# Decoder kernel, middle phase: one over the root of three norms as a power on GpSimd in place of a logarithm and an exponential on ScalarE, with the order of all turns of that phase written anew

## The chip, the cores and the metric

The kernel runs on one core of one Trainium2 chip. The metric is device time in microseconds (us), the median of three runs. The engines of the core are called by their short names: PE (TensorE, matrix products; its weight loads are PEld), DVE (VectorE), ACT (ScalarE), POOL (GpSimd) and SP (SyncE, which here only issues transfers).

## The reference

Eight sequences of 128 tokens with 128 channels go through a decoder of four layers with three sublayers each. Every sublayer is followed by a layer norm of the sum of its input and its output:

```python
def _layernorm(x, axis=-1, eps=1e-05):
    m = jnp.mean(x, axis=axis, keepdims=True)
    v = jnp.var(x, axis=axis, keepdims=True)
    return (x - m) / jnp.sqrt(v + eps)
...
    x = _layernorm(x + _L1_ffn_ref(x, L1_ffn_clip_x, L1_ffn_clip_down, L1_ffn_w_gate, L1_ffn_w_up, L1_ffn_w_down), axis=-1)
    x = _layernorm(x + _L2_attn_ref(x, L2_attn_Wq, L2_attn_Wk, L2_attn_Wv, L2_attn_Wg, L2_attn_Wo, L2_attn_g_norm_w), axis=-1)
    x = _layernorm(x + _L2_xattn_ref(x, ctx_768, mask_BxS_bf1, mask_BxS2_bf1, L2_xattn_Wq, L2_xattn_Wk, L2_xattn_Wv, ...
```

The middle phase holds the second half of L1_ffn (the down product of a quantized gated network), the norm behind it, L2_attn (retention with rotary angles, four heads, a gate), the norm behind that, and the first half of L2_xattn:

```python
        scores = jnp.einsum('bthd,bghd->bhtg', Q, K) / np.sqrt(DH).astype(np.float32)
        scores = jnp.where(vision_mask[:, None, None, :], scores, -jnp.inf)
        topv, topi = jax.lax.top_k(scores, K_TOP)
        probs = jax.nn.softmax(topv, axis=-1)
...
        attn_mean = attn.mean(axis=1)
        V = x_vision @ Wv
        c_t = jnp.einsum('btg,bgd->btd', attn_mean, V)
        c_t = c_t * text_mask[..., None]
        x = layernorm(x_text, g_norm_in, b_norm_in)
        scale_in, shift_in = jnp.split(c_t @ W_film_in + b_film_in, 2, axis=-1)
        x = x * (1.0 + mod_gate * scale_in) + mod_gate * shift_in
        y = s4d(x, log_dt, A_re, A_im, C_re, C_im, D_skip)
```

## The kernel before

The program is a row of blocks with a barrier of all engines between them. Block A (to about 306 us) holds the first five sublayers, block B (to about 325 us) the up products of L1_ffn, **block C, the middle phase (326 to about 464 us)**, what is named above, then comes a short block with the long convolution of s4d (466 to 484 us), and block E the rest.

In block C each of the eight sequences (numbers 0 to 7) is a program of steps. Four slots of memory exist, so sequences 0 to 3 run first (the first wave) and sequence 4 takes slot 0 over as soon as sequence 0 is done, and so on (the second wave). A step is named by its sublayer and its work; `l2a.rot:5` stands here for that step of sequence 5. Each engine runs its own steps of all four slots in one fixed order, which is written out by hand: `TURNS["C"][engine]` is a string in which each character is one turn of that slot. `in_turns` plays it. Letters a to d are turns of a filler, the keys and values of a later attention (`K.k0`, `K.k1`, `K.v0`, `K.v1`, `K.t0`, `K.t1`: matrix products on PE (L649, transposes L664), copies on ACT), which only need a free bank of PSUM (for this the step `l2x.scaled` of the same sequence must be done). Each step waits by semaphore for the steps that it reads from, so an engine whose next step is not ready stands still, whatever else would be ready.

The steps of one sequence in block C, in order, with the lines that the rows below show:

- `l1f.r1, r2, r3` (DVE, L1129 to L1137), `l1f.down` (PE, L1124), `l1f.y` (DVE, L1141);
- norm `n1f.`: `stats`, `aggr` (DVE, L505, L508), `lnv`, `rstd` (ACT, both through the helper line L463, on a 128x1 tile), `x` (DVE, L519), `xT` (PE, L474), `xTc` (ACT);
- `l2a.`: `qk`, `vg` (PE, L1154, L1159), `cos`, `sin` (DVE), `rot`, `qheads` (POOL, L1222, L1254), `vgc`, `expg`, `lng`, `sig` (ACT), `gn`, `gw` (POOL), `scores` (PE, L1162), `decayed` (DVE, L1230), `o` (PE), `sq` (ACT), `ms` (DVE), `lnms`, `rms` (ACT), `on`, `og` (DVE), `ogT` (PE), `ogTc` (ACT), `wo` (PE), `y` (DVE, L1245);
- norm `n2a.`, built as `n1f.`;
- `l2x.`: `qk`, `v`, `scores` (PE), `qc`, `kc`, `vc` (ACT), `scaled` (DVE, L1343), then a third norm `l2x.` (`stats`, `aggr` on DVE, `lnv`, `rstd` on ACT, `x1` on POOL, L1395), four rounds of `top` and `cut` (DVE, MAX8 L1350 and MATCH_REPLACE8 L1356: the 32 largest of 77 scores for four heads), `nmax`, `exp` (ACT), `rest` (ACT, behind `cut3`), `picked` (POOL, L1400), `sum`, `rsum`, `rmean` (DVE, L1361 to L1368), `diag` (POOL, L1406), `meanT` (PE, L1291), `meanTc` (ACT), `film` (PE, L1298), `filmc`, `outc` (ACT), `mod0`, `mod` (DVE, L1373, L1377), and a transfer by SP.

In block E the norms already go another way: the list `POWERS` names them, DVE adds epsilon (`vare`, L512) and POOL raises to the power of -0.5 (`rstd`, L490), both on a 128x1 tile.

The helper `act_fn` loads ACT's table of logarithm and exponential ahead of the first such function in a block (L461).

Of the kernel before, what the change touches and what calls it, by code (L numbers as in the profile page):

```python
# [87 lines left out]
    },  # L88
    "C": {
        "pool":  # L90
            "0001212011223333001212003132123300001122121233303011220031321233",
        "act":
            "000112210200031310112020223111202323130302301133002120110203010222ab3a31c1ba31c133b23c22a0cb2ababd13"
            "33302d00ddc1d231cd1002200010103223312000111130322223010112023201030231310000a312a2311321a2223b1111ba"
            "22b22ba303bab33331333032001321122333",
        "dve":
            "0101021202010130212323120011220333301020133112002023011132123232000001010303231031212202012121210201"
            "0332133231313210320203030300101301212123232001112221203330311322003333100201033121221110000321202302"
            "0303110112212203230312132121020102331332313132132323030333112233",
        "sp":  # L100
            "0011223300112233",
        "pe":
            "0120010212031021231320301312302001011231223a2bacba3cb33c3acbababd0d0ddc1d210cd2001023031201213201023"
            "1320301012032a31a112a1223b23babbabab333300121233",
    },
    "E": {
        "pool":
# [76 lines left out]

POWERS = ("l2yn.", "l2ym.", "n2x.", "n2f.", "n3a.", "n3x.", "n3f.")


def st_rstd(p):  # L190
    return f"dve:{p}stats dve:{p}aggr".split() + ([f"dve:{p}vare", f"pool:{p}rstd"] if p in POWERS
                                                  else [f"act:{p}lnv", f"act:{p}rstd"])
# [62 lines left out]
def st_film():  # L255
    top = [f"dve:l2x.{n}{r}" for r in range(TOP_K // 8) for n in ("top", "cut")]
    return ["pe:l2x.qk", "pe:l2x.v", "act:l2x.qc", "act:l2x.kc", "pe:l2x.scores", "act:l2x.vc", "dve:l2x.scaled",
            "dve:l2x.stats", "dve:l2x.aggr", "act:l2x.lnv", "act:l2x.rstd",
            "pool:l2x.ones", "pool:l2x.x1", top[0], "act:l2x.nmax", "act:l2x.exp", *top[1:],
            *"""act:l2x.rest pool:l2x.picked  # L260
            dve:l2x.sum dve:l2x.rsum dve:l2x.rmean pool:l2x.diag pe:l2x.meanT act:l2x.meanTc
            pe:l2x.film act:l2x.filmc act:l2x.outc dve:l2x.mod0 dve:l2x.mod
            sp:l2x.moved0 sp:l2x.moved1""".split()]
# [139 lines left out]
def build(nc, dram, out, taps_dram):  # L403
    with ExitStack() as ctx:
# [38 lines left out]
        def wk(s, a, n, rows=128):  # L443
            return M.work[0:rows, s % 4, a:a + n]
# [1599 lines left out]
        E = Events(sems, st_ffn_up())  # L2044
        with nc.Block() as block:
# [415 lines left out]
```

## Time and profile before

| | |
|---|---|
| median of 3 runs | 665.55 us (664.12 to 666.99) |
| the profiled execution's own time | 663.31 us |
| its span, first to last instruction | 661.50 us |
| busy over the span | PE 562.0 us (85%), DVE 465.4 (70%), ACT 424.7 (64%), POOL 230.6 (35%) |
| mean granted clock of TensorE | 0.932 of 2.4 GHz |

The span is 1.81 us shorter than the execution's own time, and that execution is 2.24 us below the median. The clock column of the profile says what share of the full clock PE was granted: 1.00 is 2.4 GHz, 0.50 is 1.2 GHz.

### The profile page before, as it was taken

The page shows a single profiled execution, that of the slowest core. Times are in us where ns is not written, and L with a number is a line of the kernel's source. Part 1 is how long each engine was busy: PE and PEld are TensorE (multiplying, and loading weights), DVE is VectorE, ACT ScalarE, POOL GpSimd, SP SyncE. Part 2 cuts the span into 40 slices and gives each one's busy share as a digit, 9 for nine tenths or more (in the row PEclk, how much of TensorE's full clock was granted, in tenths as well). Part 3 has the DMA queues.
Part 4 walks back from the last instruction along what each step waited for, and adds up shares of the span by engine and source line. Part 5 has one row for each costly group of instructions (what it writes and reads, how often), then busy time and mean ns, then how long its engine had stood idle before and what let it go on. Part 6 is the DMA issues. An engine that isn't in the chain of part 4 may idle for free. (4 is left out here: it accounts for less than half of the span.)

```text
span 661.5 us, 12785 instructions
## 1 busy us (share of the span) xinstructions
PE 562.0 (85%) x4031; PEld 456.8 (69%) x4031; DVE 465.4 (70%) x2085; ACT 424.7 (64%) x1413; POOL 230.6 (35%) x363
## 2 busy tenths in 40 slices
PE   4897887998998999987789789976689998599985
PEld 4894875986995889866766676743675776456854
DVE  3978887978328558585758968896168468875587
ACT  4579356798689468984258755864168536466463
POOL 0128992416004200060044235423044334634362
PEclk9899998999999999999889959967899999699996
DMA  8800000000000000003590000000000000000000
GB/s 299 305 1 0 2 0 1 9 2 1 1 1 0 1 1 1 2 1 116 147 203 13 1 4 7 1 1 6 6 2 0 1 1 1 16 1 1 1 1 16
DMA packets 19927, 19.55 MB, mean 30 GB/s; under 512 B 3122, under 2 KB 16530, under 8 KB 19860
## 3 DMA queue, kind: packets, MB, share of 16 engines
q1 hardware_dynamic: 19812, 18.61, 10.0%
q8 instruction: 32, 0.52, 0.3%
q14 instruction: 35, 0.29, 0.1%
q0 software_dynamic: 48, 0.13, 0.0%
HBM read 17.82 MB, written 0.65 MB: 28 GB/s over the span
## 5 line engine op out<-in xcount | busy, mean ns | idle before, releaser
L463 ACT ACTIVATE work<-ps 128x512 f32<-128x512 f32 (+6 forms) x360 | 162.8, 493 | 103.2 <-PE ps L734 15.0
L649 PE MATMUL ps<-ctx_all,early 96*128 96x154 f32 x512 | 72.8, 295 | 1.8 <-ACT early L463 1.7
L649 PEld LDWEIGHTS ps<-ctx_all,early 96*128 96x128 f32 x512 | 68.7, 190 | 3.3 <-issue 2.0
L803 POOL TENSOR_TENSOR xb<-xs_all,late 128x128 f32<-128x128 f32 x32 | 13.7, 431 | 129.1 <-DVE xs_all L519 129.1
L519 DVE TENSOR_SCALAR xs_all<-y,stat 128x128 f32<-128x128 f32 x96 | 37.2, 389 | 29.8 <-ACT stat L463 19.6
L463 ACT ACTIVATE work<-ps,small 128x77 f32<-128x77 f32 (+1 forms) x208 | 54.4, 447 | 4.1 <-DVE small L776 2.4
L1890 POOL TENSOR_TENSOR late<-late 128x256 f32<-128x256 f32 x64 | 44.3, 730 | 30.7 <-DVE taps L1829 16.3
L490 POOL TENSOR_TENSOR stat<-stat,eps 128x1 f32<-128x1 f32 x56 | 30.9, 556 | 65.5 <-DVE stat L512 65.1
L720 PE MATMUL ps<-work,x_all 128*128 128x308 f32 x128 | 42.3, 449 | 9.8 <-ACT work L463 8.3
L776 DVE TENSOR_REDUCE small<-ps 128x4 f32<-128x308 f32 x80 | 37.0, 471 | 8.5 <-PE ps L720 7.7
L463 ACT ACTIVATE x_all<-ps 128x128 f32<-128x128 f32 x88 | 25.1, 296 | 27.6 <-PE ps L474 27.5
L463 ACT ACTIVATE early<-ps 128x308 f32<-128x308 f32 (+3 forms) x66 | 29.6, 477 | 19.9 <-PE ps L649 8.3
L743 PE MATMUL ps<-work 128*128 128x128 f32 (+1 forms) x320 | 39.0, 277 | 3.6 <-ACT work L463 3.6
L743 PEld LDWEIGHTS ps<-work 128*128 128x128 f32 (+1 forms) x320 | 37.0, 191 | 6.4 <-ACT work L463 6.4
L813 POOL TENSOR_TENSOR work<-work,small 128x308 f32<-128x308 f32 x48 | 33.0, 700 | 19.2 <-DVE small L788 18.3
L720 PEld LDWEIGHTS ps<-work,x_all 128*128 128x128 f32 x128 | 21.4, 189 | 25.9 <-ACT work L463 19.2
L474 PE MATMUL ps<-late,xs_all 128*128 128x128 f32 x88 | 26.3, 303 | 10.8 <-DVE xs_all L519 10.6
L505 DVE BATCH_NORM_STATS2 stat<-y 128x6 f32<-128x128 f32 x112 | 32.3, 291 | 1.6
L474 PEld LDWEIGHTS ps<-late,xs_all 128*128 128x128 f32 x88 | 13.1, 148 | 22.8 <-DVE xs_all L519 18.5
L649 PE MATMUL ps<-ctx_all,late 96*128 96x154 f32 x128 | 23.4, 323 | 5.1 <-DVE work L1343 2.0
L463 ACT ACTIVATE work<-ps,late 128x128 f32<-128x128 f32 (+1 forms) x80 | 22.6, 368 | 7.8 <-PE ps L474 4.7
L1356 DVE MATCH_REPLACE8 work<-small,work 128x77 f32<-128x77 f32 x128 | 27.0, 222 | 0.0
(389 smaller groups left out, 1581.9 us busy)
## 6 DMA issues: line engine op xcount, KB each, us to landing
early<-taps_by_channel SPq DMA_DIRECT2D x2, 2048.0 KB, 18.4
late<-in_l2f_gate SPq DMA_DIRECT2D x1, 640.0 KB, 4.1
late<-in_l2f_up SPq DMA_DIRECT2D x1, 640.0 KB, 5.2
late<-in_l2f_down SPq DMA_DIRECT2D x1, 640.0 KB, 6.4
x_all<-in_xT SPq DMA_DIRECT2D x1, 512.0 KB, 4.1
early<-in_l0x_wqT SPq DMA_DIRECT2D x1, 512.0 KB, 5.3
early<-in_l0x_wo SPq DMA_DIRECT2D x1, 512.0 KB, 7.0
xs_all<-in_xS SPq DMA_DIRECT2D x1, 512.0 KB, 8.0
```

Source lines behind the costliest of these rows:

```text
L463: return nc.scalar.activation(out, src, func, **kw)
L474: tr(norm_at(s, p), M.xs[s] if z is None else z, ident).then_inc(*E.done(p + "xT", s))
L490: G.tensor_tensor(M.stat[s][:, 9:10], M.stat[s][:, 8:9], M.eps[:, 3:4], ALU.pow)\
L505: V.bn_stats(M.stat[s][:, 0:6], src).then_inc(*E.done(p + "stats", s))
L519: V.tensor_scalar(M.xs[s] if z is None else z, M.y[s][:, :], M.stat[s][:, 6:7], M.stat[s][:, 9:10], ALU.subtract, ALU.mult).then_inc(*E.do ...
L649: last = mm(piece_at(s, heads)[:, i * 2 * SK:(i + 1) * 2 * SK], W[p + name][:, (h + i) * 128:(h + i) * 128 + 128], ctx_pair, start=True, s ...
L720: mm(flat(s, 204 + k * 4 * SK, 4 * SK), M.x[s][:, :], keys_of(p, s, g)[:, k * 4 * SK:(k + 1) * 4 * SK], start=True, stop=True)\
L743: last = mm(Bk(s)[:, 384:512], probsT_of(p, s, g)[0:n, j * 128:j * 128 + 128], values_of(p, s)[0:n, (5 * g + j) * 128:(5 * g + j) * 128 + ...
L776: V.tensor_reduce(sm(s, 32 * g + 4 * k, 4), four(flat(s, 204, GK), k), AX, ALU.max, negate=True)\
L813: G.tensor_tensor(pr, pr, bc(sm(s, 32 * g + 16 + 4 * k, 4).rearrange("p (h k) -> p h k", k=1), [128, 4, SK]), ALU.mult).then_inc(*E.done(f ...
L1356: last = V.match_replace(wk(s, 692 + h * SK, SK), sm(s, 8 * h if r == 0 else 32 + 16 + 8 * (h % 4), 8), wk(s, (692 if r else 384) + h * SK ...
L1890: part = G.tensor_tensor(prod[a % 2][:, j:j + 2, :], z_all[:, a % 2 * 8 + j:a % 2 * 8 + j + 2, :], bc(u, [128, 2, 128]), ALU.mult)
```

## The change

Three names are added to `POWERS`, so in block C the three norms of all eight sequences lose `lnv` and `rstd` on ACT (48 instructions) and gain `vare` on DVE (24) and `rstd` on POOL (24). Where the power of a norm stands in POOL's program is written down by two calls and one more in `film_pool`. The five strings of block C that set the order are replaced, except SP's; the order of PE's 148 turns changes too, although none of its steps does. The line numbers of the changed kernel are one lower in most of the file.

```diff
 "C": {
     "pool":
-            "0001212011223333001212003132123300001122121233303011220031321233",
+            "0120011002231122033313000211123022103331223031002011011223220331330002111232203313012233",
...
     "pe":
-            "0120010212031021231320301312302001011231223a2bacba3cb33c3acbababd0d0ddc1d210cd2001023031201213201023"
+            "0120130101202012102032313100203201311a1ab2a3b232b2ababcabc3c33c3d0d0d1d1cdc0d22100321013012012312020"
...
-POWERS = ("l2yn.", "l2ym.", "n2x.", "n2f.", "n3a.", "n3x.", "n3f.")
+POWERS = ("n1f.", "n2a.", "l2x.", "l2yn.", "l2ym.", "n2x.", "n2f.", "n3a.", "n3x.", "n3f.")
...
     return ["pe:l2x.qk", "pe:l2x.v", "act:l2x.qc", "act:l2x.kc", "pe:l2x.scores", "act:l2x.vc", "dve:l2x.scaled",
-            "dve:l2x.stats", "dve:l2x.aggr", "act:l2x.lnv", "act:l2x.rstd",
-            "pool:l2x.ones", "pool:l2x.x1", top[0], "act:l2x.nmax", "act:l2x.exp", *top[1:],
+            "pool:l2x.ones", *st_rstd("l2x."),
+            "pool:l2x.x1", top[0], "act:l2x.nmax", "act:l2x.exp", *top[1:],
...
             G.memset(wk(s, 1386, 128, KP), 1.0).then_inc(*E.done("l2x.ones", s))
+            yield from power_pool(pool, E, s, "l2x.")
             yield E.rank("l2x.x1")
...
                 def program(s):
+                    yield from power_pool(pool, E, s, "n1f.")
                     yield from ret_pool(pool, E, s)
+                    yield from power_pool(pool, E, s, "n2a.")
                     yield from film_pool(pool, E, s)
```

The order is shown at three places.

First, ACT at the start of block C, before the change. The `stat` rows are `n1f.lnv` and `n1f.rstd`, `x_all<-ps` is `n1f.xTc`, the 128x512 row is `l2a.vgc`.

```order
393 L463 ACTIVATE late<-ps 96x4x128 x4
394 L461 ACT_TABLE_LOAD
395 L463 ACTIVATE stat<-stat,eps 128x1
396 L463 ACTIVATE stat<-stat 128x1
397 L463 ACTIVATE x_all<-ps 128x128
398 L463 ACTIVATE stat<-stat,eps 128x1
399 L463 ACTIVATE stat<-stat 128x1
```

The same place in the changed kernel, where 397, 399 and 401 are `expg:0`, `lng:0` and (first of two) `sig:0`, and 400 is `n1f.xTc:2`.

```order
393 L462 ACTIVATE late<-ps 96x4x128 x4
394 L462 ACTIVATE x_all<-ps 128x128 x2
395 L462 ACTIVATE work<-ps 128x512
396 L460 ACT_TABLE_LOAD
397 L462 ACTIVATE work<-work 128x256
398 L462 ACTIVATE work<-ps 128x512
399 L462 ACTIVATE work<-work,eps 128x256
400 L462 ACTIVATE x_all<-ps 128x128
```

The table load has moved from ahead of the first `n1f.lnv` to behind `l2a.vgc:0`, with `n1f.xTc:2` behind it.

Second, DVE around the norm `n2a.` of sequence 7, before. Row 959 is `l2a.y:7`, 961 and 963 are its `stats` and `aggr`, 966 is `n2a.x:7`; the MAX and MATCH_REPLACE rows are rounds of sequences 4 to 6.

```order
959 L1245 TENSOR_TENSOR y<-ps,xs_all 128x128
960 L1356 MATCH_REPLACE work<-small,work 128x77 x4
961 L505 BN_STATS stat<-y 128x6
962 L1356 MATCH_REPLACE work<-small,work 128x77 x4
963 L508 BN_AGGR stat<-stat 128x2
964 L1350 MAX small<-work 128x8 x8
965 L1356 MATCH_REPLACE work<-small,work 128x77 x4
966 L519 TENSOR_SCALAR xs_all<-y,stat 128x128
```

The same place in the changed kernel: 981 is `l2a.y:7`, 986 its `vare`, 988 `n2a.x:7`; 984 and one of the two in 985 belong to the third norm of sequence 6.

```order
981 L1244 TENSOR_TENSOR y<-ps,xs_all 128x128
982 L1349 MAX small<-work 128x8 x4
983 L504 BN_STATS stat<-y 128x6
984 L504 BN_STATS stat<-xs_all 128x6
985 L507 BN_AGGR stat<-stat 128x2 x2
986 L511 TENSOR_SCALAR stat<-stat 128x1
987 L1355 MATCH_REPLACE work<-small,work 128x77 x4
988 L518 TENSOR_SCALAR xs_all<-y,stat 128x128
```

Between `aggr:7` and `x:7` stood two `top` and one `cut`; now there is one `cut` between `vare:7` and `x:7`, and the rounds behind them come later.

Third, DVE at the end of block C, before. Row 994 is `l2x.cut3:7`, 996 to 998 are `sum:7`, `rsum:7`, `rmean:7`, and the pairs L1373, L1377 are `mod0` and `mod` of sequences 4 (993, 995) to 7.

```order
991 L1368 TENSOR_SCALAR small<-small,late 128x4
992 L1350 MAX small<-work 128x8 x4
993 L1373 TENSOR_TENSOR work<-work 128x128
994 L1356 MATCH_REPLACE work<-small,work 128x77 x4
995 L1377 TENSOR_TENSOR carried<-work 128x128
996 L1361 TENSOR_REDUCE small<-work 128x4
997 L1364 RECIPROCAL small<-small 128x4
998 L1368 TENSOR_SCALAR small<-small,late 128x4
999 L1373 TENSOR_TENSOR work<-work 128x128
1000 L1377 TENSOR_TENSOR carried<-work 128x128
```

The same place in the changed kernel, where 1015 is `cut3:7`, 1016 is `sum:6`, 1021 and 1022 are `mod0:5` and `mod:5`, and 1023 is `sum:7`.

```order
1015 L1355 MATCH_REPLACE work<-small,work 128x77 x4
1016 L1360 TENSOR_REDUCE small<-work 128x4
1017 L1372 TENSOR_TENSOR work<-work 128x128
1018 L1363 RECIPROCAL small<-small 128x4
1019 L1376 TENSOR_TENSOR carried<-work 128x128
1020 L1367 TENSOR_SCALAR small<-small,late 128x4
1021 L1372 TENSOR_TENSOR work<-work 128x128
1022 L1376 TENSOR_TENSOR carried<-work 128x128
1023 L1360 TENSOR_REDUCE small<-work 128x4
1024 L1363 RECIPROCAL small<-small 128x4
```

`sum:6`, `mod0:4`, `rsum:6` and `rmean:6` now stand behind the last `cut`, and `sum:7` stands behind `mod0:5` and `mod:5`.

Between the waves PE's order changes as well. Before, behind `l2x.scaled:3`, it was k0:3, meanT:0, k1:3, film:0, v0:3, v1:3, t0:2, meanT:1, t0:3, meanT:2, film:1, `l1f.down:4`. Now it is k0:3, meanT:0, k1:3, film:0, v0:3, meanT:1, v1:3, film:1, t0:2, t0:3, t1:2, `l1f.down:4`, t1:3, meanT:2. At the end PE's last steps were meanT:4, film:4, meanT:5, meanT:6, film:5, film:6, meanT:7, film:7; now meanT and film alternate for each of 4 to 7.

## Rows read from the trace of the kernel before

**Rows 1.** Engines by stretch; columns PE, PEld, DVE, ACT, POOL busy us (instructions), clock, DMA, GB/s

```profile
326.00:466.00 140.00, 114.52 (x589) 82.94 (x597) 107.91 (x590) 88.60 (x316) 49.45 (x65) 0.82 0.18 33
...
396.00:432.00 36.00, 33.66 (x194) 23.64 (x192) 31.21 (x132) 27.01 (x100) 17.07 (x23) 1.00 0.02 4
432.00:454.00 22.00, 14.54 (x48) 8.91 (x49) 20.57 (x156) 12.03 (x46) 7.34 (x9) 0.57 0.00 1
```

**Rows 2.** Groups by form, block C: busy us, mean ns, idle before

```profile
L463 ACT ACTIVATE stat<-stat,eps 128x1 f32<-128x1 f32 x24 | 7.1, 296 | 3.1 <-DVE stat L508 3.0
...
L1230 DVE TENSOR_TENSOR work<-ps,late 128x512 f32<-128x512 f32 x8 | 5.5, 685 | 0.8 <-PE ps L1162 0.7
...
L463 ACT ACTIVATE stat<-stat 128x1 f32<-128x1 f32 x24 | 4.9, 202 | 0.3
```

**Rows 3.** Waits of DVE in block C: us in total, times, longest

```profile
DVE xs_all L519 <- ACT stat L463: 5.1, 8, 1.3
```

**Rows 4.** The two new operations, in block E: ns min/median/max

```profile
L512 DVE TENSOR_SCALAR stat<-stat x56: 127/146/155, 486.5 to 657.6; 128x1 f32<-128x1 f32 x56
```

**Rows 5.** The power on POOL in block E, and who waited for it

```profile
L490 POOL TENSOR_TENSOR stat<-stat,eps x56: 537/548/638, 486.7 to 657.9; 128x1 f32<-128x1 f32 x56
...
  DVE xs_all L519: 9.1, 21
```

**Rows 6.** Timeline at the start of block C: start, us, engine

```profile
333.96 1.28 ACT L461 ACT_TABLE_LOAD   x1 [0.72 <-DVE stat L508]
...
335.81 0.35 DVE L519 TENSOR_SCALAR xs_all<-y,stat 128x128 f32<-128x128 f32 x1 [1.32 <-ACT stat L463]
```

**Rows 7.** Timeline around the norm n2a. of sequence 7

```profile
434.55 0.17 DVE L508 BATCH_NORM_AGGREGATE stat<-stat 128x2 f32<-128x6 f32 x1
...
436.28 1.09 ACT L463 ACTIVATE work<-work,small 128x77 f32<-128x77 f32 x4
...
437.46 0.84 POOL L1400 TENSOR_TENSOR work<-work 128x308 f32<-128x308 f32 x1 [3.92 <-ACT work L463]
...
437.50 0.88 DVE L519 TENSOR_SCALAR xs_all<-y,stat 128x128 f32<-128x128 f32 x1 [0.85 <-ACT stat L463]
```

**Rows 8.** Timeline of block E: two powers on POOL, an x on DVE

```profile
567.97 1.06 POOL L490 TENSOR_TENSOR stat<-stat,eps 128x1 f32<-128x1 f32 x2 [3.90 <-DVE stat L512]
...
568.55 0.35 DVE L519 TENSOR_SCALAR xs_all<-y,stat 128x128 f32<-128x128 f32 x1 [0.31 <-POOL stat L490]
```

**Rows 9.** Timeline between the waves

```profile
379.15 1.39 PE L649 MATMUL ps<-ctx_all,late 96*128 96x154 f32 x4 [1.98 <-DVE work L1343]
...
390.33 1.91 PE L1291 MATMUL ps<-work 128*77 128x128 f32 x8
...
395.34 0.83 PE L1124 MATMUL ps<-late,work 128*128 128x128 f32 x6
...
396.21 0.29 DVE L1141 TENSOR_TENSOR y<-ps,xs_all 128x128 f32<-128x128 f32 x1 [5.10 <-PE ps L1124]
397.79 0.35 DVE L519 TENSOR_SCALAR xs_all<-y,stat 128x128 f32<-128x128 f32 x1
```

**Rows 10.** Timeline of DVE before the last cut

```profile
449.86 0.47 DVE L1361 TENSOR_REDUCE small<-work 128x4 f32<-128x308 f32 x1 [0.58 <-POOL work L1400]
450.25 0.22 DVE L1368 TENSOR_SCALAR small<-small,late 128x4 f32<-128x4 f32 x1
...
452.61 0.85 DVE L1373 TENSOR_TENSOR work<-work 128x128 f32<-128x128 f32 x1
```

**Rows 11.** Timeline of the tail of block C

```profile
454.33 1.11 ACT L463 ACTIVATE work<-work,small 128x77 f32<-128x77 f32 x4 [0.32 <-DVE work L1356]
...
458.57 1.10 PE L1291 MATMUL ps<-work 128*77 128x128 f32 x8 [1.20 <-POOL work L1406]
...
460.03 1.13 PE L1298 MATMUL ps<-work 78*128 78x512 f32 x2 [0.36 <-ACT work L463]
...
462.01 0.29 DVE L1377 TENSOR_TENSOR carried<-work 128x128 f32<-128x128 f32 x1
```

More of the change, by code:

```diff
@@ L90 @@
         "pool":
-            "0001212011223333001212003132123300001122121233303011220031321233",
+            "0120011002231122033313000211123022103331223031002011011223220331330002111232203313012233",
         "act":
-            "000112210200031310112020223111202323130302301133002120110203010222ab3a31c1ba31c133b23c22a0cb2ababd13"
-            "33302d00ddc1d231cd1002200010103223312000111130322223010112023201030231310000a312a2311321a2223b1111ba"
-            "22b22ba303bab33331333032001321122333",
+            "0100102011100022102121321223033002301311301a30ab2a3b1221b2ababcab0c3c3321c23d033d002d1d11cdcd3222031"
+            "000033121011001101222123222030032303131101a30a3b2ab2212b1a3babab322330313302001311222333",
         "dve":
-            "0101021202010130212323120011220333301020133112002023011132123232000001010303231031212202012121210201"
-            "0332133231313210320203030300101301212123232001112221203330311322003333100201033121221110000321202302"
-            "0303110112212203230312132121020102331332313132132323030333112233",
+            "0101012302010101210313222223300311302201003120101002330212111132002020030201312310110101313032301321"
+            "2122120202033232331312132303030203021231010101033302121212120012222112330330312230303131132000020313"
+            "1212113002020202030211010113130121313232313220202123321303320303131213233320202113332233",
         "sp":
@@ L102 @@
         "pe":
-            "0120010212031021231320301312302001011231223a2bacba3cb33c3acbababd0d0ddc1d210cd2001023031201213201023"
-            "1320301012032a31a112a1223b23babbabab333300121233",
+            "0120130101202012102032313100203201311a1ab2a3b232b2ababcabc3c33c3d0d0d1d1cdc0d22100321013012012312020"
+            "13231030023012311a1a2bab22b23ab3abab333300112233",
     },
```

## The prediction

> **What bounds the kernel now.** I read the engines by stretch first. Block C takes 140 of the 661.5 us, and no engine is full in it: PE 114.5, DVE 107.9, ACT 88.6, POOL 49.4 [rows 1]. The whole hides two limits that take turns. In 396 to 432 PE is busy 33.7 of 36 us at the full clock, and the others wait for it; in 432 to 454 DVE is busy 20.6 of 22 us with its rounds of `top` and `cut`, PE 14.5, and PE's granted clock is 0.57 on average, so mostly the lower level, 1.2 GHz [rows 1]. The first wave has the same shape. ACT, which is relieved, is the bound of neither. Second I read DVE's waits: 5.1 us in 8 waits end with ACT's `rstd` [rows 3]. Third, the timeline at the places where a wait ends late: the start, the place between the waves, the norm `n2a.` of sequence 7, and the tail. The chain that ended last is of no help in block C, since barriers close it. It is the path through these four places that is costed below.
>
> **What is removed and added.** ACT loses 24 operations of 0.296 us and 24 of 0.202: 7.1 + 4.9 = 12.0 us of its 88.6 [rows 1, 2]. DVE gains 24 `vare` of 0.146 us, 3.5 us by their length [rows 4]. POOL gains 24 powers of 0.548: 13.2 us on 49.4, so 62.6 of 140, not a bound [rows 1, 5]. A lone norm gets longer, not shorter: 0.146 + 0.548 = 0.69 against 0.296 + 0.202 = 0.50. What can be gained is therefore queueing on ACT, and what the new order makes of it. An upper bound for the first is the 5.1 us of waits; the lower bound is 0, since in block E, where the norms go the new way, x still waited 9.1 us in 21 waits for the power [rows 3, 5].
>
> **Start, 0.** The first `n1f.rstd` comes late because ACT loads its table in front of it, 1.28 us, and DVE stands 1.32 us before `n1f.x:0` [rows 6]. The power needs no table: `x:0` can start when stats, `vare` and power are through, 0.9 us sooner (1.28 + 0.50 - 0.69 = 1.09 at most). But the load is still needed, by `expg:0`, and `n1f.xTc:2` is now queued behind it. PE wants `xTc:2` for `l2a.qk:2`, in a stretch in which PE has nothing else to do. So 0.9 us are won and up to 1.28 paid. PE has one more `l1f.down` behind it by then (0.83, [rows 9]), which makes up the difference; I take 0, with -1.1 and +1.3 as bounds. The load is 1.28 us in the row, with the next ACT operation right behind. The Trainium skill (ScalarE: Activation LUTs, What ACT_TABLE_LOAD costs) states about 1.28 us for the load and 1.38 more for a drain, 2.66 in all; by it the start would be an estimated 1.4 us worse, but this trace shows no such drain, so the row decides.
>
> **Between the waves, -0.3.** PE runs at 1.2 GHz from `K.k0:3` on, which waited for `scaled:3` until 379.15, and DVE stands 5.10 us until `l1f.down:4` is done and `l1f.y:4` starts at 396.21 [rows 9]. Now `meanT:2` is behind `down:4`. At this clock a `meanT` takes 1.91 [rows 9], less some overlap; a `t1:2` comes in; I take 1.2 us earlier for `y:4`. But `sum:3` now stands ahead of `n1f.x:4`, and it needs `cut3:3`, `rest:3` (1.1 us on ACT, as [rows 11], now behind t1:3) and `picked:3` (0.84 on POOL, as [rows 7]), and the power of sequence 4 (0.55) is behind `picked:3` on POOL. Counted from `down:4` that puts `x:4` at about 398.3 instead of 397.79 [rows 9], 0.5 later, with one `l1f.down` (0.83) more already done. Net -0.3.
>
> **The rounds of the second wave, -3.4.** From `scaled:4` to `cut3:7` DVE sets the pace. Here I count:
>
> - the wait of `n2a.x:7`. Its `aggr` is at 434.55, but on ACT `l2x.rest:4` (1.09) slipped in between `lnv` and `rstd`, so DVE stood 0.85 [rows 7]. In the new order only `cut2:5` is between `vare:7` and `x:7`, about 0.8 us, longer than a power of 0.55 [rows 5], and POOL has only an `x1` ahead. -0.85;
> - `x:7` then took 0.88 instead of the usual 0.35, as POOL's `picked:4` ran at the time [rows 7, 9]. Now `picked:4` comes after the third norms of 6. -0.53;
> - `sum:6` waited 0.58 for POOL [rows 10]. It is now behind `cut3:7`. -0.58;
> - `sum:6`, `rsum:6`, `rmean:6` and `mod0:4` move behind the last `cut`: 0.47, about 0.16, 0.22 and 0.85 [rows 10], with overlaps of some 0.08 each 1.4 us. -1.4;
> - `decayed:7` (0.69) and `n2a.x:5` (0.35) are now ahead of `scaled:4`, where DVE had time: DVE is busy 31.2 of 36 us [rows 1, 2, 9]. -0.9 with overlap;
> - six `vare` are new in it, 6 x 0.146 [rows 4]. +0.9.
>
> Sum: -0.85 - 0.53 - 0.58 - 1.4 - 0.9 + 0.9 = -3.4 (rounded). PE's order does not take this back: up to `l2x.scores:4` it has only one `l2a.scores` more. The other 18 `vare` (2.6 us) I cost at 0: they lie where DVE waits for PE, 4.8 of 36 us idle in 396 to 432 [rows 1]. Were that cover gone, it would be +2.6.
>
> **Tail, +1.5.** From the last `cut` to the end of the block are 8.0 us (`rest:7` at 454.33, last `mod` from 462.01 to 462.30) [rows 11]. They are one chain: `rest`, `picked`, `sum`, `diag`, `meanT`, `film`, `filmc`, `mod`. With `cut3:7` 3.4 us sooner PE is what is late: `rest:7` is queued on ACT behind `meanTc:5`, which needs meanT:4, film:4 and meanT:5 at 1.2 GHz, and `sum:7` on DVE behind `mod:5`, which needs `film:5`. From the durations at the lower level I get `meanTc:5` 1.4 us after `cut3:7`, and 0.1 more from `film:5`. Bounds: 0, if PE's clock is full by then, and +4.8 (third rival).
>
> **Sum.** 0 - 0.3 - 3.4 + 0 + 1.5 = -2.2. Against the profiled execution this is 663.31 - 2.2 = 661.1 (span 659.3); against the median of the three runs, 2.24 us above that execution, 665.55 - 2.2 = **663.3 us**. A change of 0.5% (3.3 us) is about what a measurement of this kernel can tell from none.
>
> **Rivals.**
>
> 1. PE keeps 2.4 GHz between the waves, or gets it back sooner. The clock fell after PE had waited for ACT and then 1.98 us for `scaled:3` [rows 9]; the new order puts those K turns elsewhere. PE's work up to `down:4` then shrinks from 15 us to under 9, the wait of 5.10 us goes but for what DVE itself needs, some 3.8 us more. -2.2 - 3.8: 659.5. Against it: DVE reaches `scaled:3` no sooner, so PE idles there as before. 0.20.
> 2. Nothing comes out: the rounds finish sooner, but PE-bound stretches and the 18 `vare` pay it back (-3.4 - 0.3 + 1.5 + 2.2): 665.5. For it speaks that PE is 94% busy in 396 to 432 [rows 1]. 0.20.
> 3. Slower: the tail at 1.2 GHz. If PE never leaves the lower level there, film:5, meanT:6, film:6, meanT:7 and film:7 stand in one row behind `meanTc:5`, each 0.7 to 0.8 longer than the 1.10 and 1.13 of [rows 11], as 1.91 in [rows 9]. The tail takes 12.8 instead of 8.0: -3.4 - 0.3 + 4.8 = +1.1, 666.7. It decides from a tail 3.7 us longer on. 0.12.
> 4. The start stalls: `xTc:2` costs its full 1.28 behind the table load and nothing is made up: 664.6. 0.10.
> 5. The small power holds DVE up. An x that meets a POOL operation of 308 columns took 0.88 [rows 7], but one that started under the second of two powers took 0.35, the plain time [rows 8]. If powers held it as well, perhaps four x in a row of powers would lose 0.5 each: 665.3. 0.05. The Trainium skill (SBUF — State Buffer, Who interferes with whom) says that the port pair is an exclusive lock for the whole instruction, which speaks for this rival; by that rule, rows 7 agree and rows 8 do not.
>
> The forecast has 0.33.
>
> **How the numbers follow.** Faster by over 0.5% means under 662.2: nearly all of rival 1 and a third of the forecast's own spread (661 to 665.5): 0.33. Slower by over 0.5%, over 668.9: the upper part of rival 3, and orders that interlock worse than I can follow: 0.10. Within: 0.57. The range reaches from rival 1 to rival 3: 659.5 to 667.5. The likeliest case's own range is 661.3 to 665.3.
>
> **What the profile would show.** ACT's 128x1 `stat` rows gone from block C; the table load behind `vgc:0`, and PE waiting under 1.3 us before `qk:2`. `l1f.y:4` still waits 3 to 5 us for PE, at a clock of 0.5 (rival 1 wrong). `n2a.x:7` starts with no wait, plain length. The last `cut` ends about 3.7 us sooner than 454.3 and the block about 2.2 sooner than 462.3. Wrong would be: another late `rstd`, now on POOL behind an operation that itself waits; or a tail of over 11 us.

## The result, and the profile after

| | median | runs | against the kernel before |
|---|---|---|---|
| kernel before | 667.06 us (662.96 to 669.91) | 22 | |
| changed kernel | 662.29 us (658.95 to 665.70) | 22 | ratio 0.9941, interval 0.9923 to 0.9960 |
| changed kernel, measured once more | 662.38 us (659.61 to 665.45) | 12 | 0.9990, interval 0.9963 to 1.0016 (before: 663.55, 17 runs) |

The ratios and their intervals are taken over the fast executions and are not the quotients of the two medians. The first measurement shows a gain of 0.6%, clear of no change; the second shows 0.1%, and its interval holds no change. The changed kernel's median is 662.3 us against the 663.3 forecast, but from a kernel before that measured 667.06 here: the medians lie 4.8 us apart in the first measurement and 1.2 in the second, where 2.2 was forecast. The spread of single executions, 7 us, is larger than the effect, and the medians of the kernel before differ by 3.5 us between the two measurements. So the document argues mostly from the traces. In them a step's place is counted from the first `l1f.r1:0` of block C, which takes the barriers and blocks ahead out of it. That count is sharp: in the two profiled executions of the changed kernel every key step up to `l2x.cut3:7`, 118 us on, lies within 0.02 us of the other.

The profiled execution of the changed kernel took 663.81 us with a span of 662.0, no less than the one of before. Block C nevertheless ran 3.35 us shorter (129.83 us from `r1:0` to the last `mod`, before 133.18); 3.44 us were lost ahead of it, in code that is the same. The engines by stretch:

```profile
326.00:466.00 140.00, 110.62 (x596) 77.84 (x602) 111.49 (x619) 82.48 (x270) 62.28 (x89) 0.88 0.18 33
396.00:432.00 36.00, 33.35 (x193) 24.24 (x194) 30.23 (x134) 23.46 (x79) 20.26 (x30) 1.00 0.01 3
432.00:454.00 22.00, 13.16 (x39) 6.93 (x38) 19.45 (x155) 11.38 (x42) 9.94 (x13) 0.59 0.01 3
```

Beside [rows 1]: ACT is 6.1 us less busy (7.0 between block C's first `r1:0` and last `mod`), not the 12.0 of the 48 durations that went: ACT starts its next operation some 0.1 us before the last one's end, so durations add up to more than busy time. POOL is 12.8 us busier. The groups by form (columns as in [rows 2]), the new operations:

```profile
L489 POOL TENSOR_TENSOR stat<-stat,eps 128x1 f32<-128x1 f32 x24 | 13.5, 562 | 22.3 <-DVE stat L511 22.1
...
L511 DVE TENSOR_SCALAR stat<-stat 128x1 f32<-128x1 f32 x24 | 3.4, 143 | 0.2
```

They cost what block E's rows said: 0.562 and 0.143 us, against 0.548 and 0.146 [rows 4, 5]. At the start the table load now stands behind `vgc:0`, and TensorE waits for `xTc:2` ahead of `l2a.qk:2` (timeline of ACT, then one row of PE):

```profile
342.34 0.60 ACT L462 ACTIVATE work<-ps 128x512 f32<-128x512 f32 x1 [3.24 <-PE ps L1158]
342.95 1.28 ACT L460 ACT_TABLE_LOAD   x1
344.25 0.42 ACT L462 ACTIVATE work<-work 128x256 f32<-128x256 f32 x1
...
345.77 1.16 PE L1153 MATMUL ps<-x_all,late 128*128 128x128 f32 x8 [0.87 <-ACT x_all L462]
```

DVE's waits in block C (us in total, times, longest), beside [rows 3]:

```profile
DVE work L1372 <- ACT work L462: 8.6, 4, 2.9
...
DVE xs_all L518 <- POOL stat L489: 2.7, 3, 1.4
...
DVE y L1244 <- PE ps L1176: 0.6, 1, 0.6
...
DVE y L1140 <- PE ps L1123: 0.2, 1, 0.2
```

Waits for `rstd` fell from 5.1 us in 8 to 2.7 in 3, and the 5.10 us of `l1f.y:4` are gone (the 0.2 us at L1140 are all that is left at that line). The largest is now that of `l2x.mod0` (L1372), mostly in the tail. TensorE between the waves (timeline; compare [rows 9]):

```profile
380.54 0.79 PE L648 MATMUL ps<-ctx_all,late 96*128 96x154 f32 x4 [1.72 <-DVE work L1342]
...
386.04 1.10 PE L1290 MATMUL ps<-work 128*77 128x128 f32 x8
387.68 0.79 PE L648 MATMUL ps<-ctx_all,late 96*128 96x154 f32 x4 [0.55 <-ACT early L462]
388.31 1.02 PE L1297 MATMUL ps<-work 78*128 78x512 f32 x2
...
391.22 0.91 PE L1123 MATMUL ps<-late,work 128*128 128x128 f32 x6 [0.32 <-DVE work L1136]
```

`K.k0:3` to `l1f.down:4` is 10.7 us here, 16.2 before. The clock granted over 379 to 392 is 0.87; before it was 0.55 over 379 to 396. And TensorE in the tail (compare [rows 11]):

```profile
445.33 1.99 PE L1290 MATMUL ps<-work 128*77 128x128 f32 x8 [6.39 <-POOL work L1406]
447.68 2.08 PE L1297 MATMUL ps<-work 78*128 78x512 f32 x2 [0.36 <-ACT work L462]
449.55 1.92 PE L1290 MATMUL ps<-work 128*77 128x128 f32 x8
...
457.84 1.91 PE L1290 MATMUL ps<-work 128*77 128x128 f32 x8
460.12 1.13 PE L1297 MATMUL ps<-work 78*128 78x512 f32 x2 [0.36 <-ACT work L462]
```

After 6.39 us without work, `meanT:4` to `meanT:7` run in one row at 1.2 GHz (1.9 to 2.1 us each, where [rows 11] have 1.10 and 1.13); `film:7` alone is at 2.4 GHz again. In the second profile `film:7` too is at 1.2 GHz (2.07 us), and block C takes 130.77 us.

### The profile page after: what moved, and what is told of

It reads as the page before. It is cut to its first block and busy times, and to the rows that moved or that the text cites. A ratio compares the mean times of both kernels' runs of the same rounds, so it can differ in the third digit from the quotient of the medians.

```text
span 662.0 us, 12785 instructions
## 1 busy us (share of the span) xinstructions
PE 562.0 (85%) x4031; PEld 454.2 (69%) x4031; DVE 466.1 (70%) x2109; ACT 418.6 (63%) x1365; POOL 243.9 (37%) x387
## 5 line engine op out<-in xcount | busy, mean ns | idle before, releaser
L489 POOL TENSOR_TENSOR stat<-stat,eps 128x1 f32<-128x1 f32 x80 | 44.5, 559 | 88.1 <-DVE stat L511 87.5
L742 PE MATMUL ps<-work 128*128 128x128 f32 (+1 forms) x320 | 40.5, 284 | 3.6 <-ACT work L462 3.6
L742 PEld LDWEIGHTS ps<-work 128*128 128x128 f32 (+1 forms) x320 | 38.5, 198 | 6.6 <-ACT work L462 6.6
L462 ACT ACTIVATE late<-ps,small 128x77 f32<-128x77 f32 x96 | 26.6, 584 | 0.5 <-DVE small L775 0.5
L648 PEld LDWEIGHTS ps<-ctx_all,late 96*128 96x128 f32 x128 | 18.8, 195 | 11.3 <-ACT early L462 5.3
```

Source lines behind the costliest of these rows:

```text
L462: return nc.scalar.activation(out, src, func, **kw)
L489: G.tensor_tensor(M.stat[s][:, 9:10], M.stat[s][:, 8:9], M.eps[:, 3:4], ALU.pow)\
L648: last = mm(piece_at(s, heads)[:, i * 2 * SK:(i + 1) * 2 * SK], W[p + name][:, (h + i) * 128:(h + i) * 128 + 128], ctx_pair, start=True, s ...
L742: last = mm(Bk(s)[:, 384:512], probsT_of(p, s, g)[0:n, j * 128:j * 128 + 128], values_of(p, s)[0:n, (5 * g + j) * 128:(5 * g + j) * 128 + ...
```

## The experiments

The theory after reading: the layout brought the gain, the power little. Its rival: the relief of ScalarE brought it. This table holds what all runs say of block C, from one profile each; end of the step, in us behind the first `l1f.r1:0`, and how long `film:7` took (1.13 us at 2.4 GHz, 2.08 at 1.2):

| run | scaled:0 | cut3:3 | n1f.x:4 | scaled:4 | cut3:7 | last mod | film:7 |
|---|---|---|---|---|---|---|---|
| before | 31.25 | 61.99 | 69.02 | 92.04 | 125.17 | 133.18 | 1.13 |
| changed | 28.66 | 59.75 | 63.32 | 88.24 | 117.92 | 129.83 | 1.13 |
| changed, second profile | 28.66 | 59.74 | 63.32 | 88.24 | 117.92 | 130.77 | 2.07 |
| e1, order alone | 28.24 | 59.65 | 63.17 | 88.32 | 118.31 | 130.22 | 1.12 |
| e2, power alone | 29.24 | 60.29 | 66.80 | 90.92 | 123.60 | 131.61 | 1.13 |
| e4, before, PE kept busy | 30.43 | 60.90 | 66.80 | 89.84 | 123.24 | 133.04 | 2.07 |
| e8, before, eight steps moved | 30.42 | 61.17 | 64.92 | 95.00 | 128.09 | 136.10 | 1.12 |
| e3, changed without `vare` | 28.34 | 59.21 | 62.92 | 87.61 | 117.10 | 129.95 | 2.08 |
| e7, changed, table first | 27.67 | 58.75 | 62.63 | 87.32 | 116.99 | 129.85 | 2.07 |
| e5, changed, tail busy | 28.66 | 59.72 | 63.30 | 88.22 | 117.91 | 129.91 | 2.08 |
| e6, changed, tail order | 28.66 | 59.74 | 63.32 | 88.23 | 119.39 | 130.48 | 2.08 |
| e9, table first and tail busy | 27.67 | 58.75 | 62.63 | 87.32 | 116.99 | 126.04 | 1.12 |

Two things must be known to read it. First, e4 and e8 keep the order of before at the start, and yet stand 0.82 us ahead of it at `scaled:0`. The profile of before had `l1f.y:0` 0.89 later than every other run; its granted clock over the first 3.8 us was 0.50, and 0.83 in e4. So 0.8 of each difference to the row "before" is that one execution's, and before is better put at 132.4 in all. That is an estimate: it takes the 0.82 us to last to the end.

Second, `film:7` is the last matmul, and its level alone is worth 0.94 us at the last `mod`: the two profiles of the changed kernel differ by nothing else. So ends are to be compared between rows with the same level of `film:7`. The columns up to `cut3:7` are free of this.

**e1, the order alone.** The kernel before, with the new strings; `lnv` and `rstd` turns put back into ScalarE's.

```diff
# the kernel before, TensorE's string
 "C": {
     "pe":
-            "0120010212031021231320301312302001011231223a2bacba3cb33c3acbababd0d0ddc1d210cd2001023031201213201023"
+            "0120130101202012102032313100203201311a1ab2a3b232b2ababcabc3c33c3d0d0d1d1cdc0d22100321013012012312020"
...
```

> The new order of block C on all four engines, but the three norms stay a logarithm and an exponential on ScalarE (put into its order at the place where the aggregate is done by the trace of the changed kernel); no additions of eps on VectorE, no powers on Pool. Theory 1, the layout brings the gain (the turns between the waves keep TensorE busy, its clock comes back early and the wait of l1f.y:4 goes; the second wave's rounds lie closer): about 3 us less than the kernel before, ratio 0.994 to 0.997. Theory 2, the power brings it (48 short ScalarE steps gone from the chains): within 1 us of the kernel before or slower, ratio 0.999 to 1.006, with l2x.scaled:0 at the place of the kernel before (29 us after block C's first l1f.r1) or later.

(The kernel before is at 31.25 us at `scaled:0`, not at the 29 that this text gives it.) Measured: 664.10 us against 666.15, ratio 0.9980 (0.9949 to 1.0010), between the figures of the two theories. The medians do not decide; the table does. With the norms still on ScalarE block C has everything that the changed kernel has, to 0.4 us: 130.22, with `film:7` at the same level. Even the early start is there, and DVE's waits for `rstd` fall as far without any power (5.1 us in 8 before):

```profile
DVE xs_all L519 <- ACT stat L463: 2.9, 4, 1.1
```

**e2, the power alone.** The changed kernel with the strings of before, the new turns put in where the statistics are done.

```diff
# the changed kernel, order of the kernel before
     "pool":
-            "0120011002231122033313000211123022103331223031002011011223220331330002111232203313012233",
+            "0120001213201122333031200012131220033132123030102001122312120333100302111222300331321233",
...
```

> The three norms as an addition of eps on VectorE and a power on Pool, in the order of the kernel before (the 48 ScalarE turns taken out, the additions put right behind the aggregates, the powers into Pool's order where the addition is done by the trace of the kernel before). Theory 1, the layout brings the gain: ratio 0.998 to 1.002, TensorE still at 1.2 GHz for some 17 us between the waves and l1f.y:4 still waiting 4 to 5 us. Theory 2, the power brings it: ratio 0.993 to 0.997, l2x.scaled:0 2 us or more earlier than before and the gap handed on to the last cut.

Measured: 664.39 against 666.15, 0.9972 (0.9940 to 1.0005), again between the figures of the two theories. In block C 131.61, so 0.8 us less than before put at 132.4. `l1f.y:4` still waits:

```profile
394.00 0.29 DVE L1140 TENSOR_TENSOR y<-ps,xs_all 128x128 f32<-128x128 f32 x1 [4.29 <-PE ps L1123]
```

and with ScalarE relieved in the old order, x still waited, now for POOL:

```profile
DVE xs_all L518 <- POOL stat L489: 4.6, 7, 1.6
```

The layout brings 2.2 of block C's 2.5 us, the power alone 0.8, and 0.4 on top of the layout; these four rows have the same level at `film:7`. Up to `cut3:7` it is 6.0 of 6.4 us for the layout, 0.75 for the power alone and 0.4 on top.

**e4, is it the clock that makes the 5.10 us?**

```diff
# the kernel before; l2x.vc:0 has read the bank
+        def idle_pe(pe, E, groups):
+            for s, n in groups:
+                yield
+                pe.wait_ge(*E.after("l2x.vc", s))
+                for _ in range(n):
+                    mm(Bk(s)[:, 256:384], ident, ident, start=True, stop=True)
...
+                E.in_turns(pe, TURNS["C"]["pe"], program, idle_pe(pe, E, [(0, 3), (0, 7)]), keys=keys)
```

> The kernel before, with 10 matmuls of the identity with itself (128 columns each, into a free stretch of PSUM) on TensorE in the two gaps ahead of K.t0:0 (3 of them) and K.k0:3 (7). Nothing else changes. Theory 1, TensorE's idle stretches ahead of 377 us made its clock fall to 1.2 GHz and the half clock made the 5.10 us wait of l1f.y:4: the clock stays up for most of 377 to 394, l1f.down:4 comes 4 to 6 us earlier, the wait shrinks below 2 us; 2 us of it are given back ahead of the second wave, so 2 to 3 us less in all, ratio 0.995 to 0.998. Rival, the clock falls anyway, or the wait is set by what stands ahead of l1f.down:4 and not by the clock: ratio 0.999 to 1.003.

Measured: 665.37 against 666.15, 0.9989 (0.9958 to 1.0021). The clock did stay up until 387 (engines by stretch):

```profile
377.20:387.00 9.80, 6.55 (x38) 4.65 (x38) 9.08 (x72) 6.43 (x25) 3.64 (x5) 1.00 0.01 2
387.00:393.80 6.80, 5.79 (x25) 5.44 (x26) 4.97 (x33) 2.30 (x5) 2.12 (x2) 0.50 0.03 7
```

but then it fell, behind gaps in which TensorE had nothing to do:

```profile
384.83 1.12 PE L1305 MATMUL ps<-work 78*128 78x512 f32 x2 [2.11 <-ACT work L463]
386.14 0.79 PE L649 MATMUL ps<-ctx_all,late 96*128 96x154 f32 x4 [0.18 <-ACT early L463]
387.45 1.40 PE L649 MATMUL ps<-ctx_all,late 96*128 96x154 f32 x4 [0.52 <-ACT early L463]
389.41 1.08 PE L664 MATMUL ps<-late,early 128*128 128x128 f32 x4 [0.56 <-issue]
```

`film:0` waits 2.11 us for ScalarE, and `l1f.y:4` still 3.97 us, only 1.4 earlier. So the half clock up to 387 was a part, not the cause; what a full clock over the whole stretch would bring is not measured. From `K.k0:3` to `l1f.down:4` are still 14.8 us. Of the 4.1 more than in the changed kernel, about 1.4 are `meanT:2`, which there stands behind `down:4`, and 2.2 are gaps (3.4 us here, 1.2 there, where `meanT:1` fills one); the rest is the stretch at 1.2 GHz. Up to `cut3:7` e4 is 1.1 us ahead of before, and at the last `mod` 0.7 behind it, since its `meanT:7` and `film:7` ran at 1.2 GHz (1.93 and 2.07 us, before 1.10 and 1.13).

**e8, is it the place of `down:4`?** Eight steps of sequence 4 are moved forward and nothing else: three on TensorE, `n1f.aggr:4` and `n1f.x:4` on VectorE, `n1f.lnv:4`, `n1f.rstd:4` and `n1f.xTc:4` on ScalarE.

```diff
# the kernel before, TensorE: l1f.down:4, n1f.xT:4, l2a.qk:4
-            "0120010212031021231320301312302001011231223a2bacba3cb33c3acbababd0d0ddc1d210cd2001023031201213201023"
+            "0120010212031021231320301312302001011231223a2bacba3cb33c3acbababd0d0ddc01d2100cd21023031201213201023"
...
```

> The kernel before with four steps of sequence 4 moved forward between the waves, and nothing else: TensorE l1f.down:4 ahead of l2x.meanT:1 (it stood behind l2x.film:1), n1f.xT:4 and l2a.qk:4 ahead of K.t1:2; VectorE n1f.aggr:4 and n1f.x:4 ahead of l2x.mod0:1; ScalarE n1f.lnv:4 and n1f.rstd:4 ahead of K.t0:3. No dummy matmuls, norms on ScalarE. The run with dummy matmuls kept TensorE at 2.4 GHz until 387 us and moved l1f.y:4 only 1.4 us. Theory A, the 5.10 us wait of l1f.y:4 is set by the place of l1f.down:4 in TensorE's order: the wait falls below 1.5 us, n1f.x:4 comes 3 to 5 us earlier, and 1 to 3 us of it reach block C's last mod: ratio 0.995 to 0.999. Theory B, the half clock sets it: n1f.x:4 less than 1.5 us earlier and the end unmoved, 0.999 to 1.002.

Measured: 668.83 against 665.31, 1.0041 (1.0008 to 1.0075): slower than either theory had it. The wait shrank to 0.97 us as theory A said, and `x:4` came 3.3 us sooner (4.10 less the 0.82); but it was not passed on, and a new row of waits followed (timeline of DVE, then of TensorE):

```profile
396.34 0.29 DVE L1141 TENSOR_TENSOR y<-ps,xs_all 128x128 f32<-128x128 f32 x1 [0.97 <-PE ps L1124]
398.77 0.34 DVE L519 TENSOR_SCALAR xs_all<-y,stat 128x128 f32<-128x128 f32 x1 [1.60 <-ACT stat L463]
402.03 0.69 DVE L1373 TENSOR_TENSOR work<-work 128x128 f32<-128x128 f32 x1 [2.91 <-ACT work L463]
```

```profile
406.72 1.52 PE L1124 MATMUL ps<-late,work 128*128 128x128 f32 x6 [1.76 <-DVE work L1137]
408.04 1.92 PE L1159 MATMUL ps<-late,x_all 128*128 128x512 f32 x2
```

`film:1` is now behind `down:4`, so `mod0:1` waits 2.91, the `r1`, `r2`, `r3` of sequences 5 and 6 behind it come late, `down:5` waits 1.76, and TensorE is at 1.2 GHz again. One step moved out of one queue pushes another back. The new layout moved `film:1` and `meanT:1` forward as well; that this is what counts is my reading, as no run moved these alone.

**e3, the price of `vare`.** 24 additions left out; eps is then missing from the norms.

```diff
# the changed kernel
-            pool.wait_ge(*E.after(p + "vare", s))
-            G.tensor_tensor(M.stat[s][:, 9:10], M.stat[s][:, 8:9],
+            pool.wait_ge(*E.after(p + "aggr", s))
+            G.tensor_tensor(M.stat[s][:, 9:10], M.stat[s][:, 7:8],
```

> The changed kernel without the 24 additions of eps on VectorE: Pool's power reads the variance itself, so eps is left out of the three norms. This prices the additions. Theory, they lie in VectorE's waits but for the rounds of the second wave, where six of them cost 0.9 us: the last cut (l2x.cut3:7) comes 0.7 to 1.5 us earlier, the start (l2x.scaled:0) under 0.3 us. Rival, all of them are paid (24 x 0.08 us of VectorE's own time and a turn more in each norm's chain): the last cut 2 us or more earlier.

Measured: 662.68 against 665.31, 0.9953 (0.9915 to 0.9991). `cut3:7` 0.82 sooner, 0.32 of it from the start (the bound was 0.3): as the theory had it, and little of the 3.4 us of additions. Against the changed kernel's first profile the last `mod` did not move, as `film:7` was at 1.2 GHz here; against the second, with `film:7` at the same level, it is 0.82 sooner, so the gain is there.

**e7, the table first.**

```diff
# the changed kernel
                 fold_late_act(act, pe_step, 4, act_step)
+                nc.scalar.preload_act_table_set("natural_log_exp_and_others")
+                table["exp_ln"] = True
```

> The changed kernel with ScalarE's table of exponential and logarithm loaded at the head of block C, behind its four copies there, instead of behind l2a.vgc:0. Theory, the load stands in the way of n1f.xTc:2 and makes TensorE wait 0.87 us ahead of l2a.qk:2: with the load ahead that wait goes, l2a.qk:2 comes 0.8 to 1.3 us earlier and l2x.scaled:0 0 to 0.8 us. Rival, the wait comes from somewhere else (n1f.x:2 by VectorE's order): l2a.qk:2 moves under 0.2 us.

Measured: 662.70 against 665.31, 0.9952 (0.9915 to 0.9990). `l2a.qk:2` ended 1.14 sooner, `scaled:0` 0.99, a little over the bound I gave, `cut3:7` 0.93. The load now lies where ScalarE has time, and ScalarE still waits 0.72 us behind it (timeline):

```profile
336.99 1.28 ACT L2150 ACT_TABLE_LOAD   x1
338.99 0.28 ACT L462 ACTIVATE x_all<-ps 128x128 f32<-128x128 f32 x1 [0.72 <-PE ps L473]
```

The last `mod` is where the changed kernel's first profile has it (129.85 against 129.83), for `film:7`, in the timeline of TensorE,

```profile
459.97 2.07 PE L1297 MATMUL ps<-work 78*128 78x512 f32 x2 [0.36 <-ACT work L462]
```

took 2.07 instead of 1.13. In the second profile of the changed kernel it did so too, and against that one e7 ends 0.92 sooner: the whole gain. With one profile of e7 and two of the changed kernel it stays open how often each level comes, and whether a `film:7` that is ready earlier meets the lower one more often.

**e5, the tail kept busy up to `meanT:4`.**

```diff
# the changed kernel, idle_pe as in e4: 2, 1 and 24 matmuls
+                E.in_turns(pe, TURNS["C"]["pe"], program, idle_pe(pe, E, [(4, 2), (4, 1), (4, 24)]), keys=keys)
```

> The changed kernel, with 27 matmuls of the identity with itself on TensorE in block C's tail: 2 ahead of n2a.xT:7, 1 ahead of l2x.qk:7, 24 in the 6.4 us gap behind l2x.scores:7. Theory: the tail is 11.9 us long behind the last cut, where it was 8.0, because TensorE runs meanT:4 to film:7 at 1.2 GHz in one row until 459.7; with the clock kept up each of these takes 1.1 us instead of 2, and the last mod comes 2 to 3.5 us earlier: ratio 0.989 to 0.992 against the kernel before (the changed kernel stands at 0.994). Rival, the clock does not stay up, or l2x.sum:7 behind mod:5 and the diag:7 behind it set the end: 0.993 to 0.996.

Measured: 661.79 against 666.15, 0.9944 (0.9914 to 0.9974), the rival's figure. Half of the theory held (a filler matmul is two records, so the first row is 24 of them):

```profile
434.53 5.52 PE L1275 MATMUL ps<-late 128*128 128x128 f32 x48
...
446.25 1.12 PE L1304 MATMUL ps<-work 78*128 78x512 f32 x2 [0.94 <-ACT work L462]
449.13 1.99 PE L1297 MATMUL ps<-work 128*77 128x128 f32 x8 [1.75 <-POOL work L1413]
451.49 2.08 PE L1304 MATMUL ps<-work 78*128 78x512 f32 x2 [0.36 <-ACT work L462]
```

`meanT:4` to `film:5` ran at 2.4 GHz and were done 3 us sooner; but TensorE waited 0.94 us ahead of `film:5` and 1.75 behind it, and the clock fell. The end was that of the changed kernel's first profile, or 0.86 sooner than the second's, whose `film:7` had the same level.

**e6, the tail's order.** `sum`, `rsum`, `rmean` of 4 to 6 further ahead on VectorE, those of 7 ahead of `mod0:5`, `diag:4` ahead of `picked:5` on Pool. With them `sum:6`, `rsum:6`, `mod0:4` and `mod:4` come to stand ahead of `cut3:7`.

```diff
# the changed kernel, the last line of VectorE's string
-            "1212113002020202030211010113130121313232313220202123321303320303131213233320202113332233",
+            "1212113002020202030211010113130121313232313220202123302010333231312132330302232333112233",
...
```

> The changed kernel with its tail laid out once more: on VectorE l2x.sum:4, rsum:4 and rmean:4 each one or two steps further ahead (rmean:4 some 2 us earlier), those of sequences 5 and 6 likewise, and sum:7, rsum:7, rmean:7 ahead of mod0:5; on Pool l2x.diag:4 ahead of picked:5. Theory, TensorE's row from meanT:4 to film:7 at 1.2 GHz sets the end and starts late because diag:4 is late: meanT:4 starts 2 to 3 us earlier, the last mod comes 1 to 2 us earlier, ratio against the kernel before 0.990 to 0.993. Rival, the end is set by cut3:7, rest:7, picked:7, sum:7 and diag:7: then the earlier start of meanT:4 brings under 0.5 us, 0.993 to 0.996.

Measured: 663.84 against 665.31, 0.9955 (0.9917 to 0.9994). `meanT:4` started 2.4 us sooner, but `cut3:7` ended 1.47 later, behind the four steps put ahead of it, and `meanT:6` waited 1.73 us for its `diag`:

```profile
444.28 1.99 PE L1290 MATMUL ps<-work 128*77 128x128 f32 x8 [4.04 <-POOL work L1406]
...
454.63 1.99 PE L1290 MATMUL ps<-work 128*77 128x128 f32 x8 [1.73 <-POOL work L1406]
```

The end was 0.65 later than in the changed kernel's first profile, and 0.3 sooner than in the second, which like it had `film:7` at 1.2 GHz. The rival's figure came, but the run does not prove its mechanism: it moved `cut3:7` as well as `meanT:4`.

**e9, both.** The table first, and the tail busy throughout.

```diff
# e7, and
+ idle_pe(pe, E, [(4, 2), (4, 1), (4, 30), (7, 1), (7, 3), (7, 7), (7, 1), (7, 1), (4, 1)])
```

> The changed kernel with the table load at the head of block C (as in the run with the table first) and with TensorE kept busy by matmuls of the identity through the whole tail: 2, 1 and 30 up to l2x.meanT:4, and 1, 3, 7, 1, 1 and 1 behind meanT:4, meanT:5, film:5, meanT:6, film:6 and meanT:7. Theory: the run with the table first gained 0.92 us up to the last cut and lost it at film:7 (2.08 us at 1.2 GHz, where it was 1.13), and the run with a busy tail lost its clock at 449 in front of meanT:6 for want of work; with both, meanT:4 to film:7 all run at 2.4 GHz, the last mod comes 3 to 4 us earlier than in the changed kernel (126 to 127 us behind the first l1f.r1, against 129.8), ratio against the kernel before 0.987 to 0.991. Rival, the clock falls in the tail even so: 129 to 130 us, ratio 0.993 to 0.996.

Measured: 657.20 us (654.20 to 658.73, 6 runs) against 663.55, **0.9902** (0.9865 to 0.9940), and beside it

> The changed kernel itself, once more beside the one above, for a second profile. Theory: block C takes the same 129.8 us to a few hundredths up to the last cut, and what differs between executions is TensorE's clock (where its fall lies against the kernel's steps), in block C's tail and in the blocks around it; ratio 0.992 to 0.997.

662.38 us, 0.9990 (0.9963 to 1.0016): the steps repeat as expected, and what differs is the level at `film:7`, but the ratio is outside the 0.992 to 0.997 given. e9 beats both kernels: its slowest execution is faster than the changed kernel's fastest in the same measurement. The engines by stretch, and TensorE at the end:

```profile
432.00:459.60 27.60, 23.26 (x152) 17.59 (x149) 23.13 (x164) 13.58 (x49) 10.98 (x14) 1.00 0.02 5
```

```profile
450.88 1.72 PE L1275 MATMUL ps<-late 128*128 128x128 f32 x14
452.80 1.10 PE L1297 MATMUL ps<-work 128*77 128x128 f32 x8 [0.20 <-POOL work L1413]
...
455.84 1.10 PE L1297 MATMUL ps<-work 128*77 128x128 f32 x8 [0.23 <-POOL work L1413]
456.78 0.39 PE L1275 MATMUL ps<-late 128*128 128x128 f32 x2
457.30 1.12 PE L1304 MATMUL ps<-work 78*128 78x512 f32 x2
```

The clock is 1.00 through the tail, every `meanT` and `film` takes 1.1 us, and block C ends 3.8 us sooner than in the changed kernel's first profile and 4.7 sooner than in its second. Of that 0.93 are the table's, ahead of the last `cut`. The rest is the tail: 9.1 us from the last `cut`, where it was 11.9 and 12.85. No run has the busy tail without the table load moved, so the two are told apart by their places alone.

## Why the prediction came out as it did

The time and the sum were near; of the five terms under the sum only that of the rounds was. The other four missed, two of them as gains and two as losses, and it was luck that these met. The places are those of the table, the 0.82 us of the start taken off.

- **Start, 0: it gave -1.8.** The table load moved behind `vgc:0` and `qk:2` waited 0.87 us, as said. What I missed is that the start gained by the order: e1, without any power, has -2.2 at `scaled:0`, the power alone -1.2, both together -1.8. I had costed only the two ends of `x:0`'s wait, and nothing of how the turns of 0 and 1 go ahead of those of 2 and 3 up to `scaled:0` (`wo:0` is 3.5 us sooner). The load itself cost 1.0 to 1.1 us (e7). The Trainium skill (ScalarE: Activation LUTs, What ACT_TABLE_LOAD costs) adds a drain of 1.38 us; by it e7 would have gained an estimated 2.66. The measurement decides, and shows 1.14 at most, and in the changed kernel's trace the ACTIVATE ahead ends at 342.94, the load runs from 342.95 to 344.23 and the next ACTIVATE starts at 344.25.
- **Between the waves, -0.3: it gave -3.5** (-1.4 at `cut3:3`, -4.9 at `n1f.x:4`). This is the step that failed, and the largest miss. I said that `y:4` would wait 3 to 5 us at a clock of 0.5; it does not wait. The result looks like rival 1, but e4 and e8 show that its mechanism is a part of it: the clock, kept up to 387, gives 1.4 us at `n1f.x:4`; the place of `down:4` alone gives 3.3 and loses more behind. e1 shows that the whole layout does it without the power. Within it I read the cause as the whole row, `meanT:1` and `film:1` into TensorE's gaps and `meanT:2` behind `down:4`, which keeps TensorE fed, so that the clock comes back on top; no run takes this row alone. The Trainium skill (TensorE: Matmul & The Clock Gate, What's actually happening) has it that the throttled state is the default and activity releases it; e9 against e5 agrees, 1.1 against 2.0 us for the same `meanT:6`.
- **Ahead of the second wave, 0: it took back 1.9** (-4.9 to -3.0 at `scaled:4`). e1 takes back 2.1. I had seen a TensorE at 94% there [rows 1] and put it into rival 2 only. It is 93% busy in the changed kernel, at a clock of 1.00; that this is what takes the gain back is argued from these shares, no run relieved it.
- **The rounds, -3.4: -3.45.** `n2a.x:7` starts at 434.06 with no wait and takes 0.34. The six steps that were to leave this stretch left it, the six `vare` came in, and the waits of `x:7` and `sum:6` are gone. The six `vare` in it cost 0.2 rather than 0.9 (e3, from `scaled:4` to `cut3:7`), the 18 others 0.6 instead of 0; together 0.8 of the 0.9 I gave. The six cost 0.7 less than forecast, and `l2a.y:7` waits 0.59 for TensorE, which I had not seen: two misses that cancel within the term. That e1 has -3.1 here and e2 only -0.4 shows that the term is the new order's, not the power's.
- **Tail, +1.5: +3.9.** I took it that TensorE would be late only until `meanTc:5`. But `sum:4` to `rmean:4` stand late on VectorE, `meanT:4` starts after 6.39 us without work, and the steps then follow at 1.2 GHz, all but `film:7` in the first profile and all eight in the second. It is the tail of rival 3, 11.9 and 12.85 us where the rival had 12.8; a tail of over 11 us was named as the sign of an error. Kept at the full clock to the end it takes 9.1 (e9).
- **The power holding VectorE (rival 5):** not seen. x took 0.345 at the median of 16 and 0.744 at most, before 0.346 and 0.877. The two of 0.74 ran beside POOL's product of 128x256 (L1260), when the power ahead of it had ended.

Sum: -1.8 + 0.4 (up to `cut3:3`) - 3.5 + 1.9 - 3.45 + 3.9 = -2.5, or -1.6 by the second profile; forecast -2.2. It came out by luck, because gains of 5.0 us more than forecast (-1.8, -3.2) met 4.7 more of losses (0.4, 1.9, 2.4). The last `cut` shows the same: 6.4 us sooner, where I had looked for 3.7. The 4.8 us between the medians of the first measurement are more than block C's profiles explain; where the rest comes from is open, and the second measurement, with 1.2, does not show it.

## What to carry to other kernels

Ahead of costing an order term by term, ask of each gain whether what follows can take it: here 4.9 us won at `n1f.x:4` met a TensorE that was full at 2.4 GHz, and 1.9 were taken back; 6.4 won at the last `cut` met a tail at 1.2 GHz, and 3.9 were taken back, until e9 kept that tail busy. Compare two profiles only where the last matmul had the same level: e3 and e7 seem to gain nothing beside one profile of the changed kernel and 0.8 and 0.9 us beside the other. And where single executions spread by 1%, a profile counted from a step of the changed block tells tenths of a microsecond that the medians of 12 runs do not.

## What the runs showed of the hardware

- Two executions of the changed kernel agree to 0.02 us over 118 us of block C, so the spread between executions does not arise there. What is seen to differ is where TensorE's clock falls: ahead of block C the changed kernel's first profile was 3.44 us longer than that of before in identical code, and had a clock of 0.53 at 60 to 67 us and 0.54 at 309 to 316, where the other had 1.00. That this makes up the whole 3.44 us is not shown.
- Matmuls that nobody reads are cheap: 0.23 us each for 128 columns at 2.4 GHz (24 of them in 5.52 us in e5), and 47 of them in the tail left `cut3:7` where e7 had it, at 116.99.
- `film:7`, the last matmul of block C, took 1.12 to 1.13 us in six of the 12 profiles and 2.07 to 2.08 in the other six, by the level granted when it came, the changed kernel itself once each.
